# GpSimd's causal select takes over the wait that a one-word sum carried

## The diff under test

The sum of words in front of each mask is taken out, with the tile `word` that it used and the setting of that tile to zero. The wait for the exponentials is the same, and the instruction that now stands behind it is the select itself. Nothing else is altered.

```diff
-        word = sb("words", [1, 17])
...
         @block.gpsimd
         def _(pool):
-            nc.gpsimd.memset(word[:, :], 0.0)
...
                 if head == "mask":
                     need(pool, exp_done, NEXP * n + 2 * tiles_until(i))
-                    nc.gpsimd.tensor_tensor(word[:, 1 + i:2 + i], word[:, 0:1], word[:, 0:1], ALU.add)
                     blk = PT[i % 4][:, i // 4 % 2, :, 0:P]
                     nc.gpsimd.affine_select(out=blk, in_=blk, pattern=[[0, 4], [1, P]], compare_op=ALU.is_ge, fill=0.0,
                                             base=0, channel_multiplier=-1).then_inc(masked, 1)
```

## The computation

```python
# x: (16, 512, 128); L, D, H = 4, 128, 16; HD = 8
mask = build_mask(H, T)                       # causal -inf + ALiBi
for i in range(L):
    xn = layer_norm(x, ln1_w[i], ln1_b[i])
    q, k, v = split_heads(xn @ in_proj_w[i].T + in_proj_b[i])
    scores = einsum('bhqd,bhkd->bhqk', q, k) / sqrt(HD) + mask
    attn = softmax(scores, axis=-1)
    x = x + einsum('bhqk,bhkd->bhqd', attn, v) @ out_proj_w[i].T + out_proj_b[i]
    xn = layer_norm(x, ln2_w[i], ln2_b[i])
    x = x + gelu(xn @ ffn1_w[i].T + ffn1_b[i]) @ ffn2_w[i].T + ffn2_b[i]
```

## The kernel as it stood

| what | value |
|---|---|
| median of three runs | 3239.64 us (3229.28 to 3243.74) |
| the profiled execution, its own time | 3232.16 us |
| its span | 3230.4 us |
| granted TensorE clock | 0.99 |
| TensorE (PE) busy | 2970.0 us, 92% |
| VectorE (DVE) busy | 2612.4 us, 81% |
| ScalarE (ACT) busy | 2393.7 us, 74% |
| GpSimd (POOL) busy | 1692.1 us, 52% |
| the mask, line 646 | 1024 times, 626 ns each |
| the sum of words, line 644 | 1024 times, 183 ns each |

### Profiler output for the unedited kernel

How to read it: one execution, slowest core, us unless ns; L and a number is a source line. 1 busy time by engine, 2 the same in 40 slices (tenths; PEclk the granted TensorE clock), 3 DMA queues, 4 the chain that set the end, 5 groups by cost and what they waited for, 6 DMA issues and landing times. The chain is left out here.

```text
span 3230.4 us, 91932 instructions
## 1 busy us (share of the span) xinstructions
PE 2970.0 (92%) x30724; PEld 1641.9 (51%) x30724; DVE 2612.4 (81%) x7224; ACT 2393.7 (74%) x4721; POOL 1692.1 (52%) x3124
## 2 busy tenths in 40 slices
PE   0279999999999999999999999999999985999999
PEld 0134555555555555555555555555555544777776
DVE  6288888888888888888888888888888833777776
ACT  0168888898898889888889898998888872333333
POOL 4346666666666666666666666666666531101010
PEclk9999999999999999999999999999999997999999
DMA  4334444444444444444444444444444412101010
GB/s 136 76 83 116 125 120 117 117 121 120 117 115 118 125 133 123 119 117 121 121 116 115 121 126 128 122 121 117 120 122 116 106 51 63 40 26 39 26 39 11
DMA packets 311249, 328.25 MB, mean 102 GB/s; under 512 B 52127, under 2 KB 273298, under 8 KB 310818
## 3 DMA queue, kind: packets, MB, share of 16 engines
q1 hardware_dynamic: 310818, 322.76, 36.8%
HBM read 219.41 MB, written 75.55 MB: 91 GB/s over the span
## 5 line engine op out<-in xcount | busy, mean ns | idle before, releaser
L466 ACT ACTIVATE probsT<-scoresT 128x512 f32<-128x512 f32 (+2 forms) x3072 | 1448.0, 527 | 263.6 <-PE scoresT L358 211.4
L556 DVE TENSOR_REDUCE nmax_before<-work 128x1 f32<-128x384 f32 (+2 forms) x1792 | 1007.3, 608 | 75.4 <-PE work L391 62.9
L374 PE MATMUL pv<-probsT,v_padded 128*32 128x512 f32 (+3 forms) x8192 | 740.9, 444 | 3.5 <-POOL probsT L646 3.3
L556 DVE TENSOR_REDUCE nmax<-work 128x4 f32<-128x512 f32 x1024 | 657.9, 684 | 63.9 <-PE work L391 56.5
L646 POOL TENSOR_SCALAR_AFFINE_SELECT probsT<-probsT 128x512 f32<-128x512 f32 x1024 | 641.1, 626 | 0.0
L391 PE MATMUL work<-k_stack,q_stack 64*128 64x128 bf16 (+3 forms) x7168 | 530.2, 244 | 61.1 <-DMA k_stack<-parts_dram 36.5
L391 PEld LDWEIGHTS work<-k_stack,q_stack 64*128 64x128 bf16 (+1 forms) x7168 | 255.3, 95 | 455.5 <-issue 178.7
L644 POOL TENSOR_TENSOR words<-words 1x1 f32<-1x1 f32 x1024 | 187.2, 183 | 535.7 <-ACT probsT L466 534.3
L354 PE MATMUL scoresT<-q_stack,k_stack 64*128 64x128 bf16 x4096 | 396.1, 222 | 9.6 <-ACT probsT L466 9.1
L358 PE MATMUL scoresT<-q_stack,k_stack 53*128 53x384 bf16 (+2 forms) x3072 | 400.3, 272 | 0.0
L354 PEld LDWEIGHTS scoresT<-q_stack,k_stack 64*128 64x128 bf16 x4096 | 184.4, 94 | 330.4 <-ACT probsT L466 223.6
(11 more groups left out here) (134 smaller groups left out, 3811.8 us busy)
## 6 DMA issues: line engine op xcount, KB each, us to landing
parts_dram<-parts SPq DMA_DIRECT2D x128, 384.0 KB, 3.3
w_of<-wof_dram SPq DMA_DIRECT2D x64, 707.0 KB, 4.8
q_stack<-parts_dram SPq DMA_DIRECT2D x256, 96.0 KB
k_stack<-parts_dram SPq DMA_DIRECT2D x256, 96.0 KB
x_ln<-residual_stream SPq DMA_DIRECT2D x64, 256.0 KB, 5.9
q_stack<-parts_dram SPq DMA_DIRECT2D x256, 64.0 KB
k_stack<-parts_dram SPq DMA_DIRECT2D x256, 64.0 KB
x_res<-residual_stream SPq DMA_DIRECT2D x64, 256.0 KB, 2.8
```

The lines of the kernel that those rows point to most:

```text
L374: last = nc.tensor.matmul(PV[32 * a:32 * a + 32, j * P:T], Vp[p][:, j, 4 * r + a, :], PT[j][:, r % 2, a, :], start=(s in (0, 12)), stop=(s ...
L466: nc.scalar.activation(to, scores, ACT.Exp).then_inc(exp_done, 1)
L556: nc.vector.tensor_reduce(to, work_bank("M", t, n, e)[:, 0:count * width].rearrange("p (m c) -> p m c", m=count), AX.X, ALU.max, negate=Tr ...
```

## Timing with the edit

The kernel needs nearly the same time, 0.25% less.

The changed kernel takes 3232.1 us (median of 20 runs, 3221.84 to 3247.31), the kernel before 3240.71 us (20 runs, 3229.28 to 3249.38). The ratio is 0.9975, with a 95% interval of 0.9963 to 0.9986: a gain of 8.6 us, small, and clear of noise.

The account below looks back on a forecast made before the run. The prediction took the order of work on TensorE (busy 393.57 of 400 us) to bound the kernel where the change acts. Shorter mask waits gave 3239.6 less 4.6, 3235 us, 8 times in 10 between 3217 and 3250 us.

Parts of the forecast that it names:

- The select starts as soon as the sum did, so masks end 0.14 us earlier: GpSimd behind the wait for exponentials: without the sum, each mask that waits ends 0.14 us earlier.
- The feared late start of a select that waits itself: Rival at GpSimd's select: setting-up after the wait costs 0.3 us beyond the 0.14 saved, about 3265 us; slower by over 0.5%: 0.13.
- Products with the values are those who gain, 4.6 us: TensorE's products with the values: their weight loads waited for a mask 133 times; shorter waits gain about 4 to 5 us.
- between 3 and 19 us: Products' gain: 3 us by the idle matmuls; upper bound 19 us if all 133 waits shorten by 0.14 us.
- Nothing else moves: Beyond masks that waited ending 0.14 us earlier, nothing was to change; the 626 ns of the select stay.
- GpSimd's own work is worth nothing: GpSimd has slack, waiting 476.4 us for exponentials, so the sum's time there is not itself worth anything.

## Review

### Why the time was right and the reason wrong

**The main cause.** The gain came through VectorE, not through TensorE's products. Twice in each transformer step VectorE merges block maxima, with an instruction that reads two tiles in SBUF. One of the two mostly falls under GpSimd's causal select, which reads SBUF too, and that merge is held until the select has ended: in the kernel before, 53 of the 54 merges that lasted over 195 ns ended 37 to 41 ns behind an instruction of GpSimd. In an undisturbed step (one of the shortest, 38.04 us before and 37.90 us after) without the sum of words the select starts and ends about 0.13 us sooner, the merge takes 0.36 instead of 0.51 us, the next reduction frees a PSUM bank sooner, and TensorE's next scores come 1.69 instead of 1.83 us after the ones before. Over all 128 merges the mean fell from 321 to 256 ns, and TensorE's matmuls waited for that reduction 5 times (3.2 us), where it was 20 times (5.8 us). What shows that the gain hangs on the merge: with it written as a reduction with one input, the kernel with the sums took 3233.3 us (ratio to the kernel before 0.9981, interval 0.9969 to 0.9992) and the one without them 3232.5 us (0.9982, 0.9973 to 0.9991), while with the two-input merge they are 8.6 us apart. The one-input merge alone thus brings 0.19%, most of the change's 0.25% and within its interval, though every select starts as late as before. How a merge that is held less becomes 8.6 us of the whole is shown in undisturbed steps only; what it leaves open stands below.

**The time: held.** Forecast was 3235 us (3217 to 3250) and a change within 0.5%; measured 3232.1 us, ratio 0.9975. The way to it was another one. An estimate by the step is 64 steps of 0.14 us, 9.0 us, close to the 8.6 us that were measured, but this nearness proves nothing, since the same sum fails for four other kernels (see what stays open).

**The select starts as soon as the sum did, so masks end 0.14 us earlier: right, but for 9 ns.** It starts 0.08 us behind the last exponential, where the sum started after 0.07 us. The feared late start of a select that waits itself, put at 0.3 us, doesn't exist; the select grew by 9 ns, so a mask that waited ends about 0.12 us earlier. (That rival's own sum was uneven: a cost of 0.3 us beyond the 0.14 us saved would put the products back by 0.3 us; 0.16 us is what a cost of 0.3 us in all would leave.)

**Products with the values are those who gain, 4.6 us: wrong.** This is the step that failed. The weight loads' waits under the mask's name fell from 36.1 to 6.3 us, but those under "issue", without a named releaser, rose from 56.2 to 83.9 us, so 92.3 us became 90.2 us, and the matmuls' own wait went from 3.0 to 1.9 us. In the undisturbed step the products start where they did, to within 0.01 us. The likely reading is that the mask was named because it ended last of what the profile could see, while the load could hardly have started sooner without it. With the one-input merge and the sums kept, the loads still waited 39.4 us for masks, and the kernel was faster all the same. The 4.6 us were chosen between 3 and 19 us without a row that gives them, and that they come near the result is chance.

**"Nothing else moves", and GpSimd's own work is worth nothing: the first wrong, the second right in its way.** With the select cut to 256 ns GpSimd had 385 us less to do, and the time was 3231.0 us, the same as the changed kernel's. But GpSimd's work isn't harmless to others: while it reads SBUF, VectorE's merge isn't finished. The prediction put VectorE at nothing, and didn't look at what that engine does just before it frees a bank.

**When masks do delay products.** With three sums behind each wait the time was 3291.9 us (ratio 1.0161), with three ahead of it 3279.0 us (1.0116), and TensorE's matmuls waited 21.0 and 17.8 us for masks, where it was 3.0 us. The first sum's 8.6 us and the 52 us of the next two are not one slope: with more sums the matmuls wait for masks as well.

**What stays open.** Two kernels had an undisturbed step as short as the changed kernel's (37.90 and 37.89 us), merges held as little (265 and 254 ns on average, where the changed kernel has 256), and not its time: one sum ahead of each wait (3240.2 us, ratio 1.000), and the 16 sums of a step in a place where GpSimd idles (3240.6 us, 1.0004). With the merge on one input the sum ahead of the wait cost nothing (3234.0 us, 0.9982), so this loss too depends on the merge, but by which steps is not settled. Two other kernels had a shorter undisturbed step than the changed kernel and no better time: the select cut to 256 ns (37.79 us; 3231.0 us), and the one-input merge with the sums kept. In the latter the starts of VectorE's residual sum, which comes once in a step, are 37.79 us apart:

```profile
993.94 0.69 DVE L589 TENSOR_TENSOR x<-work,xb 128x512 f32<-128x512 f32 x1
...
1031.73 0.69 DVE L589 TENSOR_TENSOR x<-work,xb 128x512 f32<-128x512 f32 x1
```

That is 0.24 us less than before, which would be 64 x 0.24 = 15 us, and it brought 0.19%, about 6 us. So what is gained in undisturbed steps is found in the time only in part, or not at all. It may be that something else bounds all of these kernels at some 3231 to 3234 us; if so, that the sums cost nothing beside the one-input merge is partly that bound. One rival was not run: the tile of the sums shifts the tiles behind it in SBUF, and every kernel with the two-input merge and this tile took as long as the kernel before or longer, while the two without it took 3231 and 3232 us. With the one-input merge the tile made no difference. A kernel with the tile and without the sums would tell.

### What to carry to other kernels

A small instruction of VectorE with two SBUF inputs can last as long as what GpSimd is reading at that moment. Compare its duration with its shortest one in the same trace (184 against 510 ns here), and where it stands ahead of something TensorE waits for, give it one input (moving it out from under GpSimd's work was not tried here). Expect little: it was 0.2% of this kernel. When a change shrinks a named wait, add the idle time of the same instruction under every name before calling it a gain, and when a change touches one engine, look first for the engine whose busy time fell though its program didn't change.

### What the runs showed of the hardware that was not expected

The merge ended 0.04 us behind the select in the step of before and 0.02 us in the one of after (37 to 41 ns and, mostly, 32 to 36 ns over the whole traces); free of it, it takes 182 to 184 ns. The rows for its line in the kernel before:

```profile
L562 DVE TENSOR_TENSOR nmax<-nmax,nmax_before x128: 182/184/827, 173.8 to 2600.5; 128x24 f32<-128x24 f32 x128
```

The longest took 827 ns, beneath the end of another addition of GpSimd, a sum of words and a select. The Trainium skill, page "SBUF — State Buffer", section "Who interferes with whom", says that "a DVE instruction with two SBUF inputs contends with a GpSimd instruction that reads SBUF". The trace agrees: 0.51 us under a select and 184 ns without.

The same section of the Trainium skill says that `tensor_reduce` never contends on trn2. The trace of the kernel with the one-input merge agrees: 202 to 205 ns in all 128, one of them seen in the middle of a select.

Another short instruction of VectorE was held as well, the addition of a constant to four variances a partition (line 546): it went from 276 to 209 ns on average. Nothing shows that this is worth time: with the one-input merge it took 280 ns with the sums and 212 ns without them, and those two kernels took the same time. Together the two instructions account for 16.7 us, where VectorE's busy time fell by 14.1 us; others rose a little.

Even a sum of two single words on one partition, 183 ns long, delays the instruction of GpSimd behind it by 0.14 us, for the select starts 0.14 us after the sum does (1255.79 and 1255.93 us).
